# Transposes of tiles 5 to 8 from TensorE to DMAs, and loads of tiles 8 to 16 moved to SP's queue

## The diff under test

DMAs now transpose tiles 5 to 8 as well. The loads of tiles 8 to 16 are issued by SP, behind the transposes that `LOADS_BEHIND` names, and the wait for tile 14's load is gone. `small` is loaded later. TensorE's transposes of tiles 5 to 8 and ScalarE's copies of them go; `rstd` of tiles 6 and 7 stands earlier in ScalarE's order, and some later ones move by a group.

```diff
-XT = 9
+XT = 5
+LX = 8
+LOADS_BEHIND = {5: (8,), 6: (9, 10), 7: (11, 12), 8: (13, 14), 9: (15,), 10: (16,)}
...
-ROOT_BEHIND = {18: 9, 19: 10, 20: 11, 21: 12, 23: 13, 24: 14, 26: 15, 27: 16}
+ROOT_BEHIND = {18: 9, 20: 10, 21: 11, 22: 12, 24: 13, 25: 14, 26: 15, 28: 16}
...
-            sync.wait_ge(s_x[6], 16)
-            sync.dma_start(small_sb[:, :], small[:, :]).then_inc(s_small, 16)
-
-            sync.wait_ge(s_x[NT - 3], 16)
             for t in range(XT, NT):
                 sync.wait_ge(s_xn, t + 1)
                 sync.dma_start_transpose(
                     xn.rearrange("p (c n) -> p c n", c=8)[:, :, t * 128:(t + 1) * 128],
                     xntm[t % NSLOT][:, :]).then_inc(s_xd[t - XT], 16)
+                for u in LOADS_BEHIND.get(t, ()):
+                    sync.dma_start(xin(u)[:, :], xp[u * 128:(u + 1) * 128, :]).then_inc(s_x[u], 16)
+                if t == 10:
+                    sync.dma_start(small_sb[:, :], small[:, :]).then_inc(s_small, 16)
...
-            for t in range(6, NT):
+            for t in range(6, LX):
                 load_x(t)
...
-            transposes(5)
             for i in range(12, NV5):
                 values(i)
             for t in range(5, NT):
                 values(NV5 + 2 * (t - 5))
-                if t + 1 < XT:
-                    transposes(t + 1)
                 values(NV5 + 2 * (t - 5) + 1)
...
-            xn_out(5)
-            value_out(12)
-            value_out(13)
             rstd(6)
-            value_out(14)
-            value_out(15)
+            for i in range(12, 16):
+                value_out(i)
             rstd(7)
             value_out(16)
             for t in range(5, NT):
...
-                if t + 1 < XT:
-                    xn_out(t + 1)
```

## What the kernel has to compute

```python
def reference(x, input_weights, output_weight, w1, b1, w2, b2):
    # x: (4, 4096, 1024) f32; 8 heads
    xn = layernorm(x)                                   # over the last axis
    v = xn @ input_weights.T                            # split into 8 heads of 128
    # probs: a fixed Gaussian of k - q for each head (std 1, 2, 4, 8; offset -std)
    att = einsum('hqk,bhkd->bhqd', probs, v)
    ffn = relu(xn @ w1 + b1) @ w2 + b2                  # width 4096
    return x + merge_heads(att) @ output_weight.T + ffn
```

## The kernel as it stood

| | before |
|---|---|
| time, median of 3 | 595.93 us |
| time of the profiled execution | 595.07 us |
| its span, slowest core | 593.5 us (cores: 591.8 to 593.5) |
| TensorE busy | 584.2 us (98%), 3016 matmuls |
| VectorE, ScalarE, GpSimd busy | 163.7, 138.8, 67.3 us |
| DMA transposes | 8, on SP's queue, first issued at 44.69 us |

### One profiled run, no edit

The page is one execution under the profiler, slowest core; times in us unless marked ns, Lnnn a source line. Parts: engine busy times, 40 slices in busy tenths (PEclk is TensorE's granted clock), DMA queues, the critical chain, the costliest instruction groups (busy, mean ns, idle before and its releaser), DMA issues.

```text
span 593.5 us, 7781 instructions; the slowest of 8 cores (591.8 to 593.5 us)
## 1 busy us (share of the span) xinstructions
PE 584.2 (98%) x3016; PEld 283.4 (48%) x3016; DVE 163.7 (28%) x270; ACT 138.8 (23%) x238; POOL 67.3 (11%) x84
## 2 busy tenths in 40 slices
PE   7899999999999999999999999999999999999998
PEld 6654474544444444444444444444444444444444
DVE  5578044534003031211212030303021221203033
ACT  2665550100330302121121303030212112130300
POOL 8023000797200000000000000000000000000000
PEclk9999999999999999999999999999999999999999
DMA  8996667740592001903500072090000000212034
GB/s 192 243 307 112 88 128 100 118 67 1 70 170 45 0 2 24 114 4 50 94 0 1 0 97 45 1 141 2 0 1 1 0 1 1 89 54 106 36 124 161
DMA packets 26419, 41.41 MB, mean 70 GB/s; under 512 B 9616, under 2 KB 9872, under 8 KB 26384
## 3 DMA queue, kind: packets, MB, share of 16 engines
q0 software_dynamic: 12752, 29.36, 28.6%
q1 hardware_dynamic: 13632, 11.56, 6.6%
HBM read 51.40 MB, written 8.39 MB: 101 GB/s over the span
## 4 chain that ended last, share of the span: by engine, by line
PE 96%; DMA 2%; DVE 0%; POOL 0%; issue 0%; DVEq 0%; ACT 0%; ACTq 0%; POOLq 0%
PE pb L351 37%; PE pb L332 37%; PE pb L275 9%; PE pb L313 9%; PE pb L295 2%; DMA acc<-xp 2%; PE pb L259 0%; POOL acc L177 0%; DVE xntm L428 0%; DVE st L404 0%; POOL win_sb L180 0%; DVEq L406 0%; DVE acc L479 0%; ACT rs L486 0%; DVE nw L420 0%
## 5 line engine op out<-in xcount | busy, mean ns | idle before, releaser
L351 PE MATMUL pb<-w2p,hid 128*128 128x512 bf16 (+1 forms) x1032 | 223.5, 377 | 0.0
L332 PE MATMUL pb<-xn,w1p 128*128 128x512 bf16 x1024 | 223.5, 379 | 0.0
L479 DVE TENSOR_TENSOR acc<-pb,acc 128x512 f32<-128x512 f32 x129 | 88.7, 687 | 353.1 <-PE pb L351 353.1
L571 ACT ACTIVATE hid<-pb,small_sb 128x512 bf16<-128x512 f32 x128 | 87.9, 687 | 368.7 <-PE pb L332 368.7
L351 PEld LDWEIGHTS pb<-w2p,hid 128*128 128x128 bf16 x1032 | 101.0, 98 | 120.2
L332 PEld LDWEIGHTS pb<-xn,w1p 128*128 128x128 bf16 x1024 | 100.1, 98 | 120.9
L275 PE MATMUL pb<-win_sb,xn 128*128 128x512 bf16 (+1 forms) x328 | 60.5, 343 | 2.1 <-DMA win_sb<-wint 1.1
L313 PE MATMUL pb<-wout_sb,att 128*128 128x512 bf16 x256 | 55.6, 379 | 0.0
L275 PEld LDWEIGHTS pb<-win_sb,xn 128*128 128x128 bf16 x328 | 31.5, 98 | 28.5 <-issue 3.1
L313 PEld LDWEIGHTS pb<-wout_sb,att 128*128 128x128 bf16 x256 | 24.9, 98 | 29.8
L242 POOL TENSOR_TENSOR acc<-acc,b_sb 128x1024 f32<-128x1024 f32 x16 | 37.2, 2344 | 6.1 <-DVE acc L442 6.1
(11 more groups left out here) (35 smaller groups left out, 87.0 us busy)
## 6 DMA issues: line engine op xcount, KB each, us to landing
w1p<-w POOLq DMA_DIRECT2D x4, 2048.0 KB, 19.8
w2p<-w POOLq DMA_DIRECT2D x4, 2048.0 KB, 17.6
out<-acc SPq DMA_DIRECT2D x31, 256.0 KB, 2.0
acc<-xp POOLq DMA_DIRECT2D x15, 512.0 KB, 25.8
win_sb<-wint POOLq DMA_DIRECT2D x4, 512.0 KB, 16.8
wout_sb<-woutt POOLq DMA_DIRECT2D x1, 2048.0 KB, 17.3
acc<-xp SPq DMA_DIRECT2D x1, 512.0 KB, 3.6
xh<-xp POOLq DMA_DIRECT2D x1, 512.0 KB, 34.9
```

Of the source, the lines that this page charges most:

```text
L332: mm = pe.matmul(pb[4 + g1 % 4][:, :], w1p[p % 2][:, col:col + 128], xn[:, dc * TOK + c * 512:dc * TOK + (c + 1) * 512], start=(dc == 0), ...
L351: mm = pe.matmul(pb[g2 % 4][:, 0:n], hid[i % 2][:, b * 512 + tt * 128:b * 512 + (tt + 1) * 128], w2p[p % 2][:, b * 1024 + col:b * 1024 + c ...
L479: v.tensor_tensor(dst, pb[g2 % 4][:, 0:n], dst, op=ALU.add).then_inc(s_fin, 1)
L571: sc.activation(hid[i % 2][:, b * 512:(b + 1) * 512], pb[4 + g1 % 4][:, :], AF.Relu, bias=small_sb[:, blk:blk + 1]).then_inc(s_relu, 1)
```

## Forecast, written ahead of the run

The prediction took TensorE, busy through the value products, to bound the kernel: 1.8 us of transposes saved and 3.0 us of waiting for tile 9 added make +1.2 us, so 597.2 us, range 594.0 to 600.4 us.

## Measured

Slower: a run takes 1.1% more time than it did.

The changed kernel takes 602.65 us (median of 5 runs, 600.42 to 602.97) against 595.63 us before (median of 5 runs, 595.20 to 596.12): a ratio of 1.0111, with a 95% interval of 1.0092 to 1.0131. It is 7.0 us slower.

What follows compares the result with a forecast made beforehand.

Steps and rivals of the forecast that it cites:

- The gain, 1.8 us for 32 transposes off TensorE: Between TensorE's value products: four tiles each lose eight transposes costing 0.44 us, worth 1.8 us in all.
- The queue is served in order: On SP's queue from 35.4 us: tile 9 follows four transposes and six loads, landing at 52.9 us, 3.0 us late.
- 1.4 us fixed: Part of a transpose's 3.1 us landing time beyond its 1.67 us of the DMA engines, added once to the queue's 16.1 us.
- The lateness is TensorE idling: At TensorE's value products: tile 9's 3.0 us lateness is idle time that nothing gives back, so -1.8 + 3.0 = +1.2 us.
- The way to the faster side: On the DMA engines: transposes and loads overlap, each transpose lands in time, the whole 1.8 us stay: 594.2 us; faster 0.35.

## Afterwards

### Why the prediction was wrong

The direction of the forecast was right, though only just chosen (a chance of 0.40 for slower against 0.35 for faster). The size was not: +1.2 us were forecast, to 597.2 us, and 7.0 us came, to 602.65 us, above the range.

**Main cause.** On SP's queue the loads of tiles 8 to 16 and the transposes of tiles 5 to 16 hold each other up until TensorE runs out of work, and an idle TensorE then loses half its clock (granted 0.50 on seven of the eight cores). With the loads taken from between the transposes (tiles 8 to 16 normalised from earlier tiles' data) and TensorE's and ScalarE's work in the changed kernel's order, it took 593.78 us instead of 602.65 us, and every transpose landed within 3.9 us of its issue instead of up to 10.2 us.

**The gain, 1.8 us for 32 transposes off TensorE: right, or nearly.** Without loads in the line the kernel was 1.5 us faster than the one before it on the same chip (593.78 against 595.31 us).

**"The queue is served in order": right, and mis-sized.** With 1.57 us for a load, 1.67 us for a transpose and 1.4 us fixed, a line served in order makes tile 7 about 0.3 us late (2 x 1.67 + 2 x 1.57 + 1.4 us from 35.4 us, against 43.0 us) and tile 9 3.0 us. In fact all eight cores waited 1.0 to 4.4 us for tile 7 alone, whose products started between 42.4 and 46.7 us. (On cores 0 and 4 the profile puts that wait down to a copy by ScalarE, which ended within 0.3 us of the transpose's landing.) A smaller part of this is that the forecast read its times on the latest core: seven of the eight had the products of tile 6 done by 42.6 us or sooner. The larger part is the two loads between the transposes of tiles 6 and 7. Core 3 of the changed kernel, in stretches (the last three columns are the granted clock, the DMA share and GB/s), and what moved from 44 to 45 us:

```profile
39.00:40.00 1.00, 1.00 (x6) 0.49 (x5) 0.00 (x0) 0.60 (x3) 0.17 (x1) 1.00 0.11 12
40.00:41.00 1.00, 1.00 (x7) 0.43 (x5) 0.00 (x0) 0.59 (x1) 0.62 (x3) 1.00 0.86 328
...
43.00:44.00 1.00, 0.71 (x4) 0.10 (x1) 1.00 (x2) 0.00 (x0) 0.00 (x0) 1.00 2.64 51
44.00:45.00 1.00, 0.00 (x0) 0.00 (x0) 0.93 (x3) 0.46 (x3) 0.00 (x0) 1.00 0.05 20
45.00:46.00 1.00, 0.00 (x0) 0.00 (x0) 0.61 (x2) 1.00 (x3) 0.53 (x2) 1.00 1.02 256
```
```profile
DMA packets 5, 0.02 MB, mean 20 GB/s; under 512 B 0, under 2 KB 0, under 8 KB 5
```

The two loads, issued at 36.5 to 37.6 us behind a transpose that had landed by 38.4 us, move next to nothing from 39 to 40 us (12 GB/s), and their end is slow too: from 44 to 45 us, while TensorE stands still, the last five packets of 4 KB go one after another. Tile 7's transpose, issued at 38.5 us and made of packets of under 512 B, has none among them; the rest of it moves at 256 GB/s once they are through. So it is on every core: by the packets in the trace, the transpose ends 0.91 us after the last packet of the two loads, and that packet came 4.3 to 7.6 us after the end of tile 6's transpose, where the sum had 2 x 1.57 = 3.1 us. Over the eight cores the waits for transposed tiles add up to 2.0 to 5.1 us, 3.7 on average. That the average is near the 3.0 us of the forecast is in part luck, since most of the waiting came two tiles earlier than forecast.

**"The lateness is TensorE idling", -1.8 + 3.0 us as the whole sum: the step that failed.** Two terms were missing. First, the clock: on core 5 TensorE idled 4.36 us, its granted clock fell to 0.50 (1.2 GHz), and the 32 matmuls of tiles 7 and 8 took 9.97 us, where on core 0, which had waited 1.49 us and kept 1.00 (2.4 GHz), they took 7.38 (the row below): 2.6 us more. For core 5 the sum -1.8 + 4.36 + 0.58 + 2.6 = +5.7 us comes close to the 6.1 us by which its attention started later. With 2.6 us of matmuls that nobody reads put into the idle stretch, the kernel fell to 599.37 us: more work, 3.3 us less time. The Trainium skill, page "TensorE: Matmul & The Clock Gate", section "Part 1: The HAM clock gate", says that the clock depends on how busy the array has lately been and falls to half after idling; the trace agrees (1.00 to 0.50 ahead of 46 us on core 5).

```profile
43.36 7.38 PE L278 MATMUL pb<-win_sb,xn 128*128 128x512 bf16 x32 [1.49 <-ACT vt L498]
```

Secondly, the slowest of eight cores sets the time, and waits differ from core to core and run to run: the attention started 3.7 us later than before on average over the cores, 6.1 us on the worst, and spans of the changed kernel lay between 593.9 and 601.3 us over its five runs, against 591.8 to 593.5 us in the profiled run before. The profile is of the fastest of the five runs (600.42 us); how the 2 us more of the others divide between waits and clock isn't shown. In that run cores 0 to 3 also show a granted clock of 0.81 for some 5 us around 122 us, worth about 0.9 us by an estimate (4.9 us x 0.19); no other profile has such a stretch, and its cause is open.

**The way to the faster side, transposes and loads overlapping on the engines: it did not hold.** With the loads on GpSimd's queue, free to overlap, the first transpose took 17.5 us to land and the kernel 607.93 us. Nor does it help to send two loads out one transpose earlier (599.57 us): the wait moves from tile 7 to tile 6, whose transpose now stands behind three loads. And if TensorE makes its own transposes of tiles 5 to 8 while DMAs also make them for nobody, it waits for ScalarE's copy of tile 7, which stands behind a step that needs tile 9's late load (600.50 us); late loads without those transposes cost far less (596.86 us).

### What to carry to other kernels

A transfer that an engine is about to need must not stand behind bulk loads in its queue, nor beside them on another: in this kernel every arrangement in which DMAs transposed tiles 5 to 8 among or beside these loads came out some 4 to 12.5 us slower than the kernel before, against 1.8 us to be won, and starting the transposes when most loads have landed, as the kernel before does, was the better use of the same engines. When a change can make a tuned TensorE wait by a few us, price the wait at the worst core and add the halved clock behind it, not only the idle time on average.

### What the runs showed of the hardware that was not expected

- A transpose beside loads from another queue hardly moves: 17.5 us to landing instead of 3.0 to 3.9 without loads. The Trainium skill, page "DMA: Bandwidth & Descriptors", section "Queues, rings and completion order", says that each DMA engine takes turns between the queues it has work for, a packet at a time. The trace agrees: with nine loads on the other queue, 715 packets of the loads and 716 of the transposes moved in the same 8 us on core 3, the former mostly of 4 KB, the latter of under 512 B.
- A transpose in line behind loads on the same queue was not through until the last packet of the loads was: tile 7's transpose, behind two loads, ended 0.91 us after that packet on all eight cores, also where only five packets moved in the microsecond before.
- Handing over from a transpose to a load in one queue left the engines nearly idle on four of the eight cores, at under 100 GB/s for 2 to 3 us ahead of the loads of tiles 9 and 10 (12 GB/s from 39 to 40 us on core 3, then 328), and for 1 us or less on the others. Why is open.
- Work that nobody reads can pay: 12 matmuls in an idle stretch took 3.3 us off the kernel, as they kept the granted clock at 1.00 on seven of the eight cores.
